# Leaky ReLU of a feed-forward block inside ScalarE's PSUM eviction in place of a VectorE pass

## The edit

ScalarE's eviction of the first layer takes the function Prelu with alpha 0.01 in place of Identity, with the same bias. The VectorE passes over `fT` go: two for piece 0, four for piece 1 and two in the tail, each of 128x512. The second layer waits for ScalarE's semaphore `s_fT` in place of VectorE's `s_lk`.

```diff
+SLOPE = 0.01
 SLOT = {
-    "dve_leak": ((80, 84), (155, 159, 164, 169)),
 # TensorE, second layer
-                            w.wait_ge(s_lk, rounds_before(k + 1))
+                            w.wait_ge(s_fT, rounds_before(k + 1))
                             w.wait_ge(s_res2, p)
                             t = second_layer(2 * p + n, side_ps, n)
...
-                    w.wait_ge(s_lk, rounds_before(LAST) + n + 1)
+                    w.wait_ge(s_fT, rounds_before(LAST) + n + 1)
                     second_layer(j, (moe_ps, dA[1])[n], 0).then_inc(s_f2mm, 1)
 # VectorE, pieces 0 and 1
-                    at = row("dve_leak", k)
-                    for i, ms in enumerate(ROUNDS[k]):
-                        yield next(at)
-                        part = fT[:, blocks(ms), h_held(k)]
-                        w.wait_ge(s_fT, rounds_before(k) + i + 1)
-                        dve.scalar_tensor_tensor(out=part, in0=part, scalar=0.01, in1=part,
-                                                 op0=ALU.mult, op1=ALU.max).then_inc(s_lk, 1)
 # VectorE, tail
-                for n, j in enumerate(tiles):
-                    part = fT[:, :, j % J * P:(j % J + 1) * P]
-                    w.wait_ge(s_fT, rounds_before(LAST) + n + 1)
-                    dve.scalar_tensor_tensor(out=part, in0=part, scalar=0.01, in1=part,
-                                             op0=ALU.mult, op1=ALU.max).then_inc(s_lk, 1)
 # ScalarE, pieces 0 and 1
-                            t = act.activation(fT[:, m, h_held(k)], side_ps[:, o * W[k]:(o + 1) * W[k]], ACT.Identity,
-                                               bias=fb1_s[:, m:m + 1])
+                            t = act.activation(fT[:, m, h_held(k)], side_ps[:, o * W[k]:(o + 1) * W[k]], ACT.Prelu,
+                                               bias=fb1_s[:, m:m + 1], alpha=SLOPE)
 # ScalarE, tail
                         t = act.activation(fT[:, m, j % J * P:(j % J + 1) * P], (side_ps, dA[0])[n][:, m * P:(m + 1) * P],
-                                           ACT.Identity, bias=fb1_s[:, m:m + 1])
+                                           ACT.Prelu, bias=fb1_s[:, m:m + 1], alpha=SLOPE)
```

More of the change, by code:

```diff
@@ L329, in build_block @@
         (s_zmm, s_zt, s_szm, s_yz, s_lyz, s_ytr, s_yT, s_omm, s_res1, s_postst, s_postrs, s_hn, s_h1tr, s_h1T, s_f1mm, s_fT,
-         s_lk, s_f2mm, s_res2, s_aff, s_resid) = (sem(n) for n in (
+         s_f2mm, s_res2, s_aff, s_resid) = (sem(n) for n in (
              "zmm", "zt", "szm", "yz", "lyz", "ytr", "yT", "omm", "res1", "postst", "postrs", "hn", "h1tr", "h1T", "f1mm", "fT",
-             "lk", "f2mm", "res2", "aff", "resid"))
+             "f2mm", "res2", "aff", "resid"))
         s_lst, s_lve, s_lrs, s_ln, s_laff, s_ldone = (sem(n) for n in ("lst", "lve", "lrs", "ln", "laff", "ldone"))
```

## What the kernel has to compute

```python
def _L0_attn_ref(x, ...):
    h = _mamba(x, in_proj_w, conv_w, conv_b, x_proj_w, dt_proj_w, dt_proj_b, A_log, D, out_proj_w)
    h = _ln(h + x, ln1_w, ln1_b)
    f = jnp.einsum('bld,ed->ble', h, ffn_w1) + ffn_b1
    f = jnp.where(f >= 0, f, SLOPE * f)          # SLOPE = 0.01
    f = jnp.einsum('ble,de->bld', f, ffn_w2) + ffn_b2
    return _ln(f + h, ln2_w, ln2_b)

xn = _layernorm(x)
out = x + _L0_attn_ref(xn, ...) + _L0_ffn_ref(xn, ...)   # the second: 8 experts, top 2, GELU
```

## Where the time went without the edit

| | |
|---|---|
| time, median of 3 runs (lowest to highest) | 376.57 us (376.52 to 378.84) |
| span of the profiled execution, slowest core (fastest core) | 379.8 us (364.1 us) |
| mean granted TensorE clock of that core, share of full speed | 0.827 |
| TensorE matmuls busy | 288.9 us, 76% |
| VectorE busy | 313.8 us, 83% |
| ScalarE busy | 204.0 us, 54% |
| GpSimd busy | 222.1 us, 58% |
| chain that ended last: VectorE, TensorE, issue, ScalarE | 32%, 32%, 16%, 14% |

### Profiler output for the unedited kernel

The page is one execution under the profiler, slowest core; times in us unless marked ns, Lnnn a source line. Parts: engine busy times, 40 slices in busy tenths (PEclk is TensorE's granted clock), DMA queues, the critical chain, the costliest instruction groups (busy, mean ns, idle before and its releaser), DMA issues.

```text
span 379.8 us, 4013 instructions; the slowest of 8 cores (364.1 to 379.8 us)
## 1 busy us (share of the span) xinstructions
PE 288.9 (76%) x1238; PEld 202.6 (53%) x1238; DVE 313.8 (83%) x477; ACT 204.0 (54%) x360; POOL 222.1 (58%) x192
## 2 busy tenths in 40 slices
PE   4937887599664559879979787555885879999874
PEld 3623343335343447667747344333774447888674
DVE  2662788959987889999899999999969999897424
ACT  1582645758889462477763445695434634323130
POOL 3236243726677896953697576687978624426001
PEclk9985998599885668999999999855686787888777
DMA  6249921201133410002002100205041110000000
GB/s 147 70 122 283 238 49 33 30 16 42 30 97 78 141 32 28 1 2 85 29 28 76 34 29 28 72 1 124 16 106 33 42 29 18 10 2 21 34 2 28
DMA packets 16006, 21.70 MB, mean 57 GB/s; under 512 B 2728, under 2 KB 10576, under 8 KB 15728
## 3 DMA queue, kind: packets, MB, share of 16 engines
q1 hardware_dynamic: 15984, 21.44, 21.4%
HBM read 20.29 MB, written 1.15 MB: 56 GB/s over the span
## 4 chain that ended last, share of the span: by engine, by line
DVE 32%; PE 32%; issue 16%; ACT 14%; DMA 4%; POOL 1%; SPq 1%; DVEq 0%; POOLq 0%; ACTq 0%
DVE hrows L880 17%; DVE y L893 9%; PE hT L573 5%; PE moe_ps L860 5%; PE pre_ps L591 3%; PE side_ps L732 3%; DMA win_s<-in_win 2%; PE moe_ps L839 2%; PE side_ps L710 2%; PE pre_ps L596 2%; ACT hid L1353 2%; DMA bconv_s<-in_bconv 2%; PE side_ps L699 1%; DVE pre_ps L932 1%; PE side_ps L724 1%
## 5 line engine op out<-in xcount | busy, mean ns | idle before, releaser
L1371 POOL TENSOR_TENSOR bu<-xs,bbc 128x1024 f32<-128x1024 f32 (+2 forms) x66 | 151.1, 2293 | 72.3 <-DVE hrows L880 47.3
L1128 ACT ACTIVATE dA<-dt,nega 128x256 f32<-128x256 f32 (+1 forms) x180 | 93.0, 541 | 93.7 <-DVE hrows L880 93.6
L880 DVE TENSOR_TENSOR_SCAN hrows<-dA,carry,bu 128x256 f32<-128x256 f32 (+1 forms) x124 | 121.2, 995 | 2.3 <-POOL bu L1371 1.6
L573 PE MATMUL hT<-ident,hrows 128*128 128x128 f32 x512 | 92.4, 322 | 40.2 <-DVE y L893 22.5
L573 PEld LDWEIGHTS hT<-ident,hrows 128*128 128x128 f32 x512 | 70.3, 164 | 73.0 <-DVE hrows L880 32.6
L893 DVE SCALAR_TENSOR_TENSOR y<-hT,cT,y 128x512 f32<-128x512 f32 x128 | 92.9, 727 | 7.1 <-PE hT L573 7.1
L880 DVE TENSOR_TENSOR_SCAN hrows<-dA,bu 128x256 f32<-128x256 f32 x56 | 35.9, 673 | 6.4 <-ACT dA L1128 6.3
L839 PE MATMUL moe_ps<-xnT,m_s 128*128 128x512 f32 x64 | 34.0, 657 | 3.5 <-ACT hid L1341 2.8
L860 PE MATMUL moe_ps<-m_s,hid 128*128 128x256 f32 x128 | 34.1, 416 | 0.0
L860 PEld LDWEIGHTS moe_ps<-m_s,hid 128*128 128x128 f32 x128 | 26.6, 212 | 4.5 <-issue 0.5
L1526 POOL TENSOR_TENSOR hid<-hid,grow 128x512 f32<-128x512 f32 x16 | 21.8, 1376 | 7.1 <-DMA grow<-g_rows 7.0
(11 more groups left out here) (204 smaller groups left out, 407.5 us busy)
## 6 DMA issues: line engine op xcount, KB each, us to landing
bbc<-b_rows SPq DMA_DIRECT2D x32, 128.0 KB, 3.0
bbc<-b_rows SPq DMA_DIRECT2D x16, 256.0 KB, 3.2
grow<-g_rows SPq DMA_DIRECT2D x16, 256.0 KB, 3.3
m_s<-in_m SPq DMA_DIRECT2D x2, 1024.0 KB, 12.0
win_s<-in_win SPq DMA_DIRECT2D x2, 512.0 KB, 6.9
f_s<-in_f SPq DMA_DIRECT2D x2, 512.0 KB, 14.2
xres<-in_x SPq DMA_DIRECT2D x1, 1024.0 KB, 17.8
out_y<-h SPq DMA_DIRECT2D x3, 256.0 KB, 2.2
```

The costliest lines, as they stand in the source:

```text
L573: t = pe.transpose(hT[i % NHT][:, g * P:(g + 1) * P], hrows[:, (q * G + g) % (GROUPS * G), at:at + P], ident[:, :])
L880: dve.tensor_tensor_scan(hrows[:, s % (GROUPS * G), 0:W[k]], dA_tile(s), bu_tile(i)[:, r, :], carry[:, n, g:g + 1] if k else 0.0, ALU.mult ...
L1128: act.activation(dA_tile(s), dt[:, g, held(k)], ACT.Exp, scale=nega[:, g, n:n + 1]).then_inc(s_dA, 1)
L1371: pool.tensor_tensor(bu_tile(i), xs[:, blk, held(k)], bbc[q % NBB][:, 0:W[k]].unsqueeze(1).to_broadcast([P, n, W[k]]), ALU.mult).then_inc( ...
```

## Timing with the edit

New time over old: 0.985, so faster.

The changed kernel takes 371.83 us, median of 5 runs (371.21 to 373.92), against 376.97 us before (376.52 to 381.02, 5 runs). The ratio is 0.985, with a 95% interval of 0.981 to 0.989: 5.7 us less, 4.3 to 7.1 us. In some runs the cores of one die show a lower granted clock and take longer; these runs are left out of the ratio.

A forecast was written before the change was run, and what follows sets the result against it. VectorE was taken to carry the scans up to about 313 us, TensorE to set the pace from 313.3 to 349 us. The sum was 376.57 - 2.5 = 374.1 us, range 371.6 to 377.0 us.

The forecast's parts named there:

- TensorE as a floor: From 313.3 to 349 us TensorE, busy 35.67 of 35.70 us, sets the pace; VectorE savings there cannot end the stretch sooner.
- TensorE's one idle time of 2.47 us: TensorE waits for a scan until 313.33 us; scans come up to 4.08 us earlier, but the gain stops at 2.47 us.
- the later two passes: Last two of the six passes in the scan stages: they fall into the TensorE stretch and give nothing.
- First feed-forward stage: Near 170 us, the chain of waits runs through ScalarE and TensorE; its two passes give 0 to 0.5 us.
- Tail: First pass ends at 369.13 us, next weight load begins at 369.30 us behind TensorE's own work; passes nearly hidden, 0.1 us.
- ScalarE unchanged: In ScalarE's evictions, the parametric form takes the 672 ns of the present 128x512 eviction and no extra table load.
- the way to a slower kernel: Two 1.28 us table loads around each of three evictions add 6.4 us, giving 380.5 us; slower by over 1%: 0.05.

## Looking back

### Why the direction was right and the gain was too small

**The main cause.** The gain comes from VectorE's time in the second feed-forward stage, the 22 scan slots from 154 to 176 (of 192, counted from 0). That stage took 29.1 us before and 22.3 us after on two cores that are otherwise alike, 6.9 us of the 7.3 us that they differ by from the scan of slot 64 to the end. VectorE was busy 28.16 of its 29.15 us; the four passes of the leaky ReLU held it for 6.83 us and made it wait 1.0 us more for ScalarE's evictions (0.24, 0.25 and 0.51 us ahead of three of them). With four idle passes put back into the changed kernel, which no engine waits for, the stage took 28.55 us again and the time was that of before (ratio 0.999). There a granted TensorE clock of 0.90 or of 1.00 in the slots from 160 to 176 made no difference: 17.9 us on every core. With the change made in the second stage alone, the time fell by 3.9 us (1.4 to 6.3 us).

**A pass was charged with GpSimd's time.** Undisturbed, a pass takes 0.69 us. Those of this stage took up to 2.5 us, and each long one ended 0.55 us behind one of GpSimd's 2.35 us products. With the products cut to a quarter, the same passes took 0.69 to 0.86 us. With an operation in their place that reads one SBUF tensor, 0.69 us was enough in the middle of a product. VectorE's addition into `y`, the same instruction with one tensor in PSUM, never took over 0.75 us on core 4, while a scan of two SBUF tensors took 2.97 us in place of 1.27 us beside a product. The Trainium skill, page "SBUF — State Buffer", section "Who interferes with whom", says that a VectorE instruction with two SBUF inputs contends with a GpSimd instruction that reads SBUF, and that the later one stands until the other is done; the runs agree: each long pass ended 0.55 us behind the product's end. The forecast took the durations as they stood in the trace, so this did not spoil its sum.

**The step that failed: TensorE as a floor.** The forecast said that TensorE, busy 35.67 of 35.70 us behind the first two passes, paces what follows; it cut the gain off at TensorE's one idle time of 2.47 us there and gave the later two passes nothing. That was read on core 1, the slowest core of the profiled execution, whose granted clock was 0.78 in this stage; on cores 2 to 7 it was 0.91 to 0.94. Core 4 before against core 0 after, the stage gave 6.9 us in place of 2.5: 4.83 us in the slots from 154 to 160, which hold the first two passes (10.65 to 5.82 us), and 2.05 us in those from 160 to 176, which hold the later two (18.50 to 16.45 us).

Two things about the floor were wrong. TensorE's idle time in the stage was 4.5 us on core 4 (29.15 - 24.61), not 2.47 us. And its busy time was not a fixed amount: it fell from 24.61 to 22.08 us while the granted clock went from 0.94 to 1.00. Before, every core's clock was at 0.50 for some 3.4 us in the middle of the stage, on core 4 right behind 3.30 us in which TensorE was almost idle; after, no core's was.

TensorE does become a limit, but a lower one. On the three cores of the changed kernel whose clock was 0.94 or 0.95 in this stage, since it began at 0.50, TensorE was busy 23.8 to 24.1 of 24.2 to 24.5 us. At that clock, about the one before, the gain is 4.6 to 5.0 us, near TensorE's idle time of 4.5 us on core 4; at 1.00 it is 6.9 us.

On core 1 itself TensorE's 27.51 us of work in 30.23 us would have left 2.7 us, an estimate from that row that is near the forecast; but no core of the changed kernel ran this stage at such a clock, so this is not shown. The windows view of a second core, or the granted clock by stage, would have told the two cases apart.

**The whole.** 374.1 us was forecast, 2.5 us less; 371.83 us was measured, and 5.7 us less by the ratio (4.3 to 7.1). That the time fell just inside the forecast range of 371.6 to 377.0 us is luck, since no term of the sum reaches that far. The time is that of the slowest core. In the profiled execution of the changed kernel this was core 3, one of the three with the lower clock, which took 24.3 us for the stage in place of 22.3 us. That would keep part of the 7.3 us from the measured time; the timed runs have no trace, so it is not shown for them.

**First feed-forward stage, forecast 0 to 0.5 us.** Right: from slot 64 to slot 128 six cores took 134.5 us before, the other two 135.4 and 136.0 us, and all took 134.5 to 134.6 us after. The passes there lasted 0.69 us on core 4, where no product ran beside them, and ScalarE and TensorE were the chain on core 1.

**Tail, forecast 0.1 us.** It gave 0.4 us from slot 191 to the end, core 4 before against core 0 after (26.9 to 26.5 us, at granted clocks of 0.90 and 0.91). On core 1 TensorE was still busy when the first pass ended; on core 4 its weight loads waited 0.36 us for the pass. The kernel before, core 4, and then the kernel after, core 0, timeline:

```profile
354.59 1.59 PEld L732 LDWEIGHTS moe_ps<-f_s,yT 128*128 128x128 f32 x8 [0.36 <-DVE yT L1059]
```

```profile
347.30 1.60 PEld L732 LDWEIGHTS moe_ps<-f_s,yT 128*128 128x128 f32 x8
```

**ScalarE unchanged.** Right: the parametric eviction of 128x512 takes 681 ns against 672 ns, and there are 12 table loads before and after, so the way to a slower kernel, two extra loads around each eviction, did not come about. The Trainium skill, page "ScalarE activation tables: per-element evaluation and per-set limits", section "What a function is on this engine", says that with the same operands the instruction costs the same whichever function's table it reads; the trace agrees to 9 ns, with alpha as one operand more.

### What to carry to other kernels

Before a busy engine is taken as a floor, read the same stage on a second core and its granted clock: a floor on the slowest core of one execution need not be that of the others, and a busy time read at one clock does not hold at another (24.61 us at 0.94, 22.08 us at 1.00 here). An elementwise pass that VectorE makes over SBUF in a stage that it paces costs its whole time in the queue; with two SBUF inputs beside a busy GpSimd, that was up to 2.5 us in place of 0.69 us here. Moving such a function into an eviction that ScalarE makes anyway cost 9 ns an eviction.

### What was not expected of the hardware

A VectorE pass with both inputs in SBUF that starts 0.4 us into a GpSimd product ends 0.55 us behind the product's end (2.48 us in place of 0.69 us), while one with a single SBUF input passes beside it undisturbed (0.69 us).
